# An expert's first 512 slots in one pass: weights stationary and 512 rows moving, rows over 512 in tiles between, two raw weight buffers

**Trace summary.** The page is one execution under the profiler, slowest core; times in us unless marked ns, Lnnn a source line. Parts: engine busy times, 40 slices in busy tenths (PEclk is TensorE's granted clock), DMA queues, the critical chain, the costliest instruction groups (busy, mean ns, idle before and its releaser), DMA issues.

```text
span 845.4 us, 13004 instructions
## 1 busy us (share of the span) xinstructions
PE 791.5 (94%) x3764; PEld 655.6 (78%) x3765; DVE 351.7 (42%) x791; ACT 318.6 (38%) x487; POOL 268.8 (32%) x313
## 2 busy tenths in 40 slices
PE   4999999628999999999999999999999999999993
PEld 3777888527888888888888888888888888888882
DVE  5886758685113621172216223511361172244111
ACT  6784755432214512262127125311441262262120
POOL 4346210003233422361216315322341262243311
PEclk9999999659999999999999999999999999999997
DMA  7247678628111811173116513712281164111111
GB/s 237 47 75 138 150 162 175 256 105 326 25 31 34 317 39 25 27 263 95 32 30 201 159 25 88 271 25 37 46 302 37 25 224 136 25 37 25 30 32 25
DMA packets 55873, 91.72 MB, mean 108 GB/s; under 512 B 7344, under 2 KB 40496, under 8 KB 49712
## 3 DMA queue, kind: packets, MB, share of 16 engines
q1 hardware_dynamic: 45728, 71.64, 27.2%
q0 software_dynamic: 9408, 19.42, 12.0%
q10 hardware_dynamic: 720, 0.46, 0.2%
HBM read 64.97 MB, written 18.15 MB: 98 GB/s over the span
## 4 chain that ended last, share of the span: by engine, by line
PE 86%; DVE 7%; DMA 2%; issue 2%; ACT 1%; POOL 0%; POOLq 0%; ACTq 0%; DVEq 0%
PE bank L720 23%; PE bank L718 23%; PE bank L719 23%; PE bank L734 4%; PE bank L631 3%; PE bank L632 3%; PE bank L633 3%; PE bank L712 2%; PE bank L653 1%; DMA xg<-xn_rows,gather_at 1%; DVE bn L782 1%; DVE wc_lo L823 1%; PE bank L671 1%; PE bank L646 1%; DVE mv L791 1%
## 5 line engine op out<-in xcount | busy, mean ns | idle before, releaser
L718 PE MATMUL bank<-w_hi,xT_hi 128*128 128x512 f32 x576 | 229.0, 398 | 4.3 <-DVE xT_lo L1019 4.3
L720 PE MATMUL bank<-w_hi,xT_lo 128*128 128x512 f32 x576 | 225.9, 392 | 0.0
L719 PE MATMUL bank<-w_lo,xT_hi 128*128 128x512 f32 x576 | 225.2, 391 | 0.0
L1042 DVE TENSOR_TENSOR h<-bank,h 128x512 f32<-128x512 f32 x72 | 49.8, 692 | 294.0 <-PE bank L720 293.8
L718 PEld LDWEIGHTS bank<-w_hi,xT_hi 128*128 128x128 f32 x576 | 108.9, 189 | 26.3 <-DVE xT_lo L1019 4.7
L720 PEld LDWEIGHTS bank<-w_hi,xT_lo 128*128 128x128 f32 x576 | 108.7, 189 | 23.4
L719 PEld LDWEIGHTS bank<-w_lo,xT_hi 128*128 128x128 f32 x576 | 108.9, 189 | 21.8
L718 PE MATMUL bank<-w_hi,hT_hi 128*128 128x512 f32 x288 | 118.7, 412 | 0.0
L559 ACT ACTIVATE h<-bank 128x512 f32<-128x512 f32 x72 | 43.1, 599 | 197.4 <-PE bank L720 197.4
L720 PE MATMUL bank<-w_hi,hT_lo 128*128 128x512 f32 x288 | 112.6, 391 | 0.0
L719 PE MATMUL bank<-w_lo,hT_hi 128*128 128x512 f32 x288 | 112.3, 390 | 0.0
(11 more groups left out here) (145 smaller groups left out, 924.2 us busy)
## 6 DMA issues: line engine op xcount, KB each, us to landing
w_raw<-in_units SPq DMA_DIRECT2D x48, 1024.0 KB, 5.9
joint<-xs_parts SPq DMA_DIRECT2D x64, 128.0 KB, 3.8
out_x<-XT SPq DMA_DIRECT2D x17, 256.0 KB, 3.6
XT<-in_x SPq DMA_DIRECT2D x16, 256.0 KB, 7.0
xn_rows<-xnb SPq DMA_DIRECT2D x16, 256.0 KB, 2.5
xg<-xn_rows,gather_at POOLq DMA_INDIRECT x37, 3.4
out_x<-y,add_at POOLq DMA_INDIRECT x36
gate_row<-gate_rows,gate_at POOLq DMA_INDIRECT x36
```

The source lines that it names most:

```text
L718: pe.matmul(B[bank][:], stat_hi, hi, start=start, stop=False)
L719: pe.matmul(B[bank][:], stat_hi, lo, start=False, stop=False)
L720: return pe.matmul(B[bank][:], stat_lo, hi, start=False, stop=stop)
L1042: dve.tensor_tensor(h[:, j, :], B[2 * j + 1][:], h[:, j, :], ALU.mult).then_inc(h_out, 1)
```

**Starting point.**

| what | value |
| --- | --- |
| median of 3 runs | 847.83 us |
| span of the profiled execution | 845.4 us |
| PE busy in the span | 791.5 us (94%) |
| DVE, ACT, POOL busy | 351.7, 318.6, 268.8 us (42, 38, 32%) |
| share of PE in the chain that ended last | 86% |
| first expert matmul starts | 188.67 us |
| last product of the last tile starts | 831.90 us |
| tiles of 128 slots in the run | 36 |
| tiles of the eight experts, told by the weight splits between them | 5, 5, 5, 4, 5, 4, 4, 4 |
| PE busy and granted clock from 230 to 800 us | 100%, 1.00 |

**Computes.**

```python
x = x + conv(_ln_c(x))
t = _to_tokens(x)                                  # 2048 tokens x 512
x_n = _ln_t(t)
probs = softmax(x_n @ gate_w.T)                    # 8 experts
w, idx = top_k(probs, 2); w = w / w.sum(-1)
h = silu(x_n @ w1[e]) * (x_n @ w3[e])              # 512 -> 1024, for expert e
t = t + sum_e full_w[:, e] * (h @ w2[e])           # 1024 -> 512
```

**Patch.** Each expert is handled once in a main pass over its first 512 slots, with four gathered buffers of 128 rows. In the first products the weights are stationary (128 of a unit's columns at a time) and 512 rows are moving, so that the hidden values come out with hidden units in partitions; eight blocks `m` of 128 hidden units follow one another over two pairs of banks. The second products take these as stationary operands, 128 rows at a time, without a transpose. Slots over 512 of an expert go through the former form of a tile (`pe_more`), between the first and second products of the main pass. The raw weight buffers are two in place of six, so that unit `k` is loaded once unit `k - 2` has been split, and the splits are spread over the pass: units 0 and 1 of the next expert during the second products, units 2 to 5 during the expert's own first products. VectorE makes all low halves. GpSimd gathers four tiles of rows ahead, and issues the four adds of an expert one after another, each after the one before has landed. Routing tables for the tile order are replaced by a count of tiles over 512 for each expert. The diff, cut to its core:

```diff
             def load_unit(e, k):
-                sp.dma_start(w_raw[k][:], units[bass.ds(e, 1), k, :, :].rearrange("e p (c n) -> p (e c) n", c=4)
+
+                if k >= 2:
+                    sp.wait_ge(lo_ready[k - 2], e + 1)
+                elif not isinstance(e, int) or e > 0:
+                    sp.wait_ge(lo_ready[k + 4], e)
+                sp.dma_start(w_raw[k % 2][:], units[bass.ds(e, 1), k, :, :].rearrange("e p (c n) -> p (e c) n", c=4)
                              ).then_inc(raw_in[k], 16)
...
-            for k in range(UNITS):
+            for k in range(4):
                 load_unit(0, k)
             sp.wait_ge(gates_made, 1)
             sp.dma_start(gate_dram.rearrange("(t p e) o -> p t (e o)", t=NT, e=E), gates[:]).then_inc(gate_st, 16)
+            for k in range(4, UNITS):
+                load_unit(0, k)
             with sp.Fori(1, E) as e:
                 for k in range(UNITS):
-                    sp.wait_ge(lo_ready[k], e)
                     load_unit(e, k)
...
+            def add_rows(e, k):
+
+                scaled, before, copied = (held(pool, v) for v in (e * MAIN + (k + 1), e * (16 * MAIN) + 16 * k, e + 1))
+                if k:
+                    pool.wait_ge(spare_st, 16)
+                pool.wait_ge(y_out, scaled)
+                if k or not isinstance(e, int) or e > 0:
+                    pool.wait_ge(y_st, before)
+                if k == 0:
+                    pool.tensor_copy(dst_at[:], dst_i[:, bass.ds(e * GRID, MAIN)]).then_inc(dst_copied, 1)
+                    pool.wait_ge(spare_st, 16)
+                    pool.wait_ge(dst_copied, copied)
                 pool.indirect_dma_start(
-                    out=gate_row[:], out_offset=None, in_=gate_dram,
...
+                    out=out, out_offset=bass.IndirectOffsetOnAxis(ap=dst_at[:, k:k + 1], axis=0),
+                    in_=y[k % 2][:], in_offset=None, compute_op=ALU.add).then_inc(y_st, 16)
...
+            def unit_hi(e, k):
+
+                if not isinstance(e, int) or e > 0:
+                    if k < 4:
+                        act.wait_ge(up_free, e)
+                    else:
+                        act.wait_ge(down_ps, e * MAIN)
+                high_half(act, e, k)
...
+            def pool_expert(e, following):
+
+                if not isinstance(e, int) or e > 0:
+                    add_rows(e - 1, MAIN - 1)
+                if following is not None:
+                    next_rows(following)
+                when_over(pool, e, lambda r: fetch_more(e, r, 0))
+                row_gates(e)
+                when_over(pool, e, lambda r: add_more(e, r))
+
+                def rest(r, j):
+                    fetch_more(e, r, j)
+                    add_more(e, r)
+
+                when_more(pool, e, rest)
+                for k in range(MAIN - 1):
+                    add_rows(e, k)
...
+            def act_expert(e, following):
+
+                if not isinstance(e, int) or e > 0:
+                    weighted(e - 1, MAIN - 1)
+                for m in range(HID):
+                    silu(e, m)
+                    hid_hi(e, m)
+                    if m in (0, 1, 3, 4):
+                        unit_hi(e, (2, 3, None, 4, 5)[m])
+                    if m == HID - 2:
+                        when_over(act, e, more_rows_hi)
+                when_over(act, e, lambda r: act_more(e, r))
+
+                def rest(r, j):
+                    more_rows_hi(r)
+                    act_more(e, r)
+
+                when_more(act, e, rest)
+                if following is not None:
+                    unit_hi(following, 0)
+                    rows_hi(following, 0)
+                    unit_hi(following, 1)
+                    rows_hi(following, 1)
+                weighted(e, 0)
+                if following is not None:
+                    rows_hi(following, 2)
...
-            def turn_tokens(n):
-                pe.wait_ge(xg_in, n * 16)
+            def turn_rows(e, k, opens):
+                pe.wait_ge(xg_in[k], e * 16 + 16)
+                if k >= 2:
+                    pe.wait_ge(rows_lo_out, e * MAIN + (k - 1))
                 for q in range(NQ):
-                    ins = pe.transpose(B[6][:, P * q:P * q + P], xg[:, q, :], ident[:])
+                    ins = pe.transpose(B[X_BANK[k % 2]][:, P * q:P * q + P], xg[k][:, q, :], ident[:])
+                    if opens and q == 0:
+                        ins.then_inc(up_free, 1)
                 ins.then_inc(xg_ps, 1)
 
-            def product(bank, stat_hi, stat_lo, k, c, start, stop):
-
-                hi, lo = w_hi[k][:, c, :], w_lo[k][:, c, :]
-                pe.matmul(B[bank][:], stat_hi, hi, start=start, stop=False)
-                pe.matmul(B[bank][:], stat_hi, lo, start=False, stop=False)
-                return pe.matmul(B[bank][:], stat_lo, hi, start=False, stop=stop)
-
-            def pe_tile(t, split):
+            def product(out_ap, stat, moving, start, stop):
+
+                pe.matmul(out_ap, stat[0], moving[0], start=start, stop=False)
+                pe.matmul(out_ap, stat[0], moving[1], start=False, stop=False)
+                return pe.matmul(out_ap, stat[1], moving[0], start=False, stop=stop)
+
+            def halves(k, c, cols):
+                return w_hi[k][:, c, cols], w_lo[k][:, c, cols]
+
+            def hidden(e, m):
+
+                for half in range(2):
+                    k, bank = 2 * (m // 4) + half, 2 * (m % 2) + half
+                    if m % 4 == 0:
+                        pe.wait_ge(lo_ready[k], e + 1)
+                    if m >= 2 and half == 0:
+                        pe.wait_ge(h_out, e * HID + (m - 1))
+                    for c in range(NQ):
+                        ins = product(B[bank][:], halves(k, c, slice(P * (m % 4), P * (m % 4) + P)),
+                                      (rowsT_hi[:, c, :], rowsT_lo[:, c, :]), c == 0, c == NQ - 1)
+                    ins.then_inc((gate_ps, up_ps)[half], 1)
+
+            def down(e, s):
+
+                if s >= 2 or not isinstance(e, int) or e > 0:
+                    pe.wait_ge(y_out, e * MAIN + (s - 1))
+                rows = slice(P * s, P * s + P)
+                for m in range(HID):
+                    k = 4 + m // 4
+                    if s == 0:
+                        if m % 4 == 0:
+                            pe.wait_ge(lo_ready[k], e + 1)
+                        pe.wait_ge(hid_lo_out, e * HID + (m + 1))
+                    ins = product(B[Y_BANK[s % 2]][:], (hidT_hi[:, m, rows], hidT_lo[:, m, rows]),
+                                  halves(k, m % 4, slice(0, L)), m == 0, m == HID - 1)
+                ins.then_inc(down_ps, 1)
+
+            def turn_more(r):
+                pe.wait_ge(more_in, r * 16 + 16)
+                for q in range(NQ):
+                    ins = pe.transpose(B[6][:, P * q:P * q + P], more_xg[:, q, :], ident[:])
+                ins.then_inc(more_ps, 1)
+
+            def pe_more(e, r, j):
 
                 def up(k):
-
-                    pe.wait_ge(lo_ready[k], split)
+                    if k % 2 == 0:
+                        pe.wait_ge(h_out, e * HID + (HID - 1 + k // 2))
+                    for c in range(NQ):
+                        ins = product(B[k][:], (xT_hi[:, c, :], xT_lo[:, c, :]), halves(k, c, slice(0, 512)),
+                                      c == 0, c == NQ - 1)
+                    ins.then_inc(more_up_ps, 1)
+
+                def turn_h(half):
+                    pe.wait_ge(more_h, r * 2 + (half + 1))
                     for c in range(4):
-                        ins = product(k, xT_hi[:, c, :], xT_lo[:, c, :], k, c, c == 0, c == 3)
-                    ins.then_inc(unit_done, 1)
-
-                def turn_h(j):
-                    pe.wait_ge(h_out, t * 2 + (j + 1))
-                    for c in range(4):
-                        ins = pe.transpose(B[4 + j][:, P * c:P * c + P], h[:, j, P * c:P * c + P], ident[:])
-                    ins.then_inc(hT_ps, 1)
-
-                def down(j, chunks):
+                        ins = pe.transpose(B[X_BANK[half]][:, P * c:P * c + P], h[:, half, P * c:P * c + P], ident[:])
+                    ins.then_inc(more_hT_ps, 1)
+
+                def down_more(half, chunks):
                     for c in chunks:
-                        ins = product(7, hT_hi[:, j, c, :], hT_lo[:, j, c, :], 4 + j, c,
-                                      j == 0 and c == 0, j == 1 and c == 3)
+                        ins = product(B[0][:], (hT_hi[:, half, c, :], hT_lo[:, half, c, :]),
+                                      halves(4 + half, c, slice(0, L)), half == 0 and c == 0, half == 1 and c == 3)
                     return ins
 
-                pe.wait_ge(xT_lo_out, t + 1)
+                pe.wait_ge(more_lo_out, r + 1)
+                if j is not None:
+                    pe.wait_ge(more_y_out, r)
                 up(0)
                 up(1)
                 up(2)
                 turn_h(0)
                 up(3)
```

(138 more changed lines are left out.)

289 lines of the change are left out of this document (162 added, 127 removed).

**Outcome.** Change in run time: -3.4%.

| | before | after |
| --- | --- | --- |
| median | 847.87 us (847.49 to 848.0, 4 runs) | 818.46 us (817.78 to 819.78, 4 runs) |
| ratio after to before | | 0.9658 (95% interval 0.9644 to 0.9672) |
| span of the profiled execution | 845.4 us | 818.1 us |
| first expert product starts | 188.67 us | 191.15 us |
| last expert product starts | 831.90 us | 805.69 us |

The kernel is 29.4 us faster. The profiled execution of after took 819.78 us itself, 1.3 us over its median, so that the spans differ by 27.3 us only.

A forecast was written before the change was run, and what follows sets the result against it. TensorE was taken to bound the expert stage: 847.8 - 28 (hidden transposes) + 2 (start) + 2 (small stalls) = 824, less perhaps 2 for shorter routing tables: 822 us, 8 in 10 between 814 and 834.

The forecast's parts named there:

- the hidden transposes: Expert stage on TensorE: transposing of hidden rows goes, 64 groups at 0.44 us each, 28 us won.
- The pace of a product: TensorE's products in the expert stage: pace taken as unchanged, as is the number of products.
- The start: Start of expert stage: second gather's 2.2 us wait goes, first product some 4 us later for four split tiles; net 2 us lost.
- shorter routing tables: Routing: shorter tables perhaps take 2 us off the 824 us sum.
- The small waits: Expert stage: 2 us in all allowed for small stalls at the seams and at branches.
- Two raw buffers: Weight loads and splits: 30 us for six units, under 65 us and more of 288 products; waits expected to be hidden.
- The forecast's way to a slower kernel: ScalarE and VectorE block on late raw units: one unhidden 5.9 us load per expert costs 47 us, near 867 us; slower 0.06.
- The end: Kernel's end: last add starts about 2 us earlier after its rows, but may queue behind three adds; nothing net.

**Why the prediction was right, and what sized it.**

**The cause of the gain is TensorE's time on the hidden transposes** (those that turned the hidden rows for the second products). The prediction took 64 groups of four transposes at 0.44 us, 28 us, off an engine that never waits in the steady part. The changed kernel took 818.46 us against 847.87 us. With 64 groups of transposes put back into it, and all else as changed, it took 847.27 us, a ratio of 0.9994 (0.9985 to 1.0003) to the kernel before. So everything else that the change did (weights stationary, one pass of 512 rows, two raw buffers, adds in a row) comes to nothing in sum. The kernel before with its hidden transposes left out, and GpSimd's weight subtraction moved to VectorE, took 814.50 us without any single pass.

**The pace of a product was taken as unchanged; it fell a little.** It is 0.2279 us before and 0.2272 us after, 1.9 us over the stage. The swapped operands are not the reason: with the transposes put back into the changed kernel it was 0.2281 us, and without them in the old order 0.2273 us. The slower products are the ten behind each group, of which 0.44 us holds the first alone; from the eleventh on both kernels have 0.2267 us. A group costs about 0.47 us and not 0.44.

**The start was put at 2 us net lost, and shorter routing tables at 2 us won; together they are 0.2 us lost.** The first product starts 2.5 us later (191.15 against 188.67 us), where 4 were forecast, and an idle 2.3 us for the second gather went. That the first product waits for four split tiles was right. The tables are done 2.9 us sooner on VectorE (182.95 against 185.81 us). Of this some 0.8 us can have reached TensorE, by my estimate: the first row split starts at 184.96 us, and behind tables of the old length it would have had to wait until 185.8. So both terms were put too high, and they cancelled each other in the forecast, which is luck.

**The small waits were put at 2 us; they are 5.1 us.** This is the term that was mis-sized most on the side of loss. 3.3 us of it are three gaps at the passage to the next expert, behind the experts of exactly four tiles. There the hidden rows of the last block are split by ScalarE and VectorE just before the next expert's weights, and the next rows' split stood behind 1.9 + 2.3 us of weight work; behind an expert with a fifth tile the first weight split starts 1.6 us sooner after the turns. With the rows' split put ahead of the weights' the gaps were gone and the kernel took 815.45 us. The prediction's sum for the weight supply was one of throughput, and did not ask where in the engines' order each piece stands.

**Two raw buffers hide the loads.** The forecast had 30 us of loads and splits for an expert against 65 us and more of products. With every unit loaded twice, one load behind the other, the kernel took 819.86 us, a ratio of 0.9661 against 0.9658. The forecast's way to a slower kernel, one unhidden load at each expert and 867 us, had no part in the run.

**The end was put at nothing net; it is 1.1 us shorter** (12.4 us from the last product's start to the end, against 13.5). The last add (of an expert's results to the output rows) was forecast to start about 2 us sooner behind its rows, unless it queued behind the three before it. It starts 2.8 us behind the last product's start, against 3.7, so 0.8 us sooner, and it does queue: it waited for the third add, which had started 5.6 us before it, to land:

```profile
808.53 1.54 POOL L475 DMA_INDIRECT out_x<-y,dst_at  x1 [4.07 <-DMA out_x<-y,dst_at]
```

Together: 68 groups less are 29.8 us, the pace 1.9, the gather's wait 2.3, and against them 5.1 us of new gaps, 2.5 us at the start and 0.4 us for one more product at half clock; with 1.1 us at the end this makes 27.1 us of the 27.3 us between the spans. The forecast was a gain of 26. The transposes brought 3.7 us more than its 28 (the pace 1.9, four groups of gathered rows that fell out of this stretch 1.8), the end 1.1 more, the small waits took 3.1 more, and the start and the half clock 0.6. So the mechanism and its main term were right, and that the sum came within about 1 us is in part errors that cancelled. The rest of the 3.5 us between the forecast of 822 us and the median is scatter of the executions: the spans differ by 27.3 us and the medians by 29.4, and the profiled execution of the changed kernel was 1.3 us over its median.

**What to carry to other kernels.**

Where TensorE never waits, count its instructions: a small transpose costs its own distance and some of the next products', and a loop order in which a product comes out the way the next one wants it is worth those. The throughput of a buffer chain says little about stalls; look at what stands ahead of the needed piece on each in-order engine, in the case with the least slack (here the experts of exactly four tiles). Prove a cause by putting the suspected cost back into the new kernel: taking it out of the old one can set off a collision of its own, as it did here.

**What the runs showed of the hardware that I had not expected.**

VectorE's subtraction of two SBUF operands, 128x512, took up to 4.01 us and not 0.69 while GpSimd subtracted 128x2048 from SBUF (5.3 us), and ended 0.55 us after it. With one operand in PSUM it took 0.69 us in the same place. Seven such meetings, and the half clock behind some of them, cost 24 us of 839 (838.87 against 814.50 us with GpSimd's part moved away); the seven waits alone are 16.5 us (2.36 us each) by the distances between starts.

A wait of TensorE of about 2 us was in places followed, five products later, by eight products at 1.2 GHz (granted clock 0.50 from 448.4 to 451.4 us, in the kernel without hidden transposes); the wait of 2.18 us in the kernel before was not, and neither was one of 3.20 us in the kernel without hidden transposes. And 26 transposes of an identity in the wait for the first rows had the clock at its full 2.4 GHz by the first product, where 13 products ran at half clock without them: 816.59 us against 818.46.

Behind a group of four 128x128 transposes it is not one product that is slower but ten: the first is followed after 0.31 us and not 0.23, and the next nine after 0.227 to 0.235 us on average, 0.03 us in all over the 0.2267 us of the rest. The 64 groups put back into the changed kernel show it as well, although nobody reads their results, so it is not what other engines do with a turned tile. Why it is so no run shows.

The gap at the passage to the last expert, where TensorE's program passes its branches and runs straight into the second products, was 0.7 us in the changed kernel and none to 0.6 us in its variants; no run was made for it and its cause stays open.
